# Reading a DRAM-transposed buffer in six pieces instead of two, and an earlier place for the matmuls that use it

### Which function is being tuned?

```python
def _L0_conv_ref(x, W1, b1, W2, b2, coef):
    xc = jnp.transpose(x, (0, 3, 1, 2))
    xu = _upsample_rfft(xc)                       # 64x64 -> 128x128, band-limited
    h = jnp.transpose(xu, (0, 2, 3, 1))
    h = h @ W1.T + b1                             # 96 -> 384 channels
    h = coef[:, 0] + coef[:, 1] * h + coef[:, 2] * (h * h)
    h = h @ W2.T + b2                             # 384 -> 96 channels
    hc = jnp.transpose(h, (0, 3, 1, 2))
    hl = _lpf_rfft(hc, cutoff=0.5)                # low-pass
    out = hl[:, :, ::2, ::2]                      # back to 64x64
    return jnp.transpose(out, (0, 2, 3, 1))

x = x + _L0_conv_ref(_gn(x), ...)                 # _gn: group norm over 32 groups
t = _to_tokens(x)
t = t + _L1_attn_ref(_ln_t(t), ...)
t = t + _L1_ffn_ref(_ln_t(t), ...)
```

### What does the change do?

The buffer `zt` and the matrix `down_h` are laid out by chunks of four blocks, so that `z` can be read in six pieces of 16 partitions, each as soon as its two columns_down results have been sent. The row downsampling moves from the fills behind blocks 7, 8, 11, 12, 15 and 16 to those behind blocks 5 to 10, and eight of the twelve column downsamplings to the fills that this leaves, behind blocks 11 to 18. The order of SyncE's program changes with it.

```diff
--- before.py
+++ after.py
@@ -33,7 +33,6 @@
 HALF = GRID // 2
 NB = GRID // RB
 CHUNK = 4
-PART = NB // 2
 
 
 def row_of(i, r):
@@ -57,7 +56,7 @@
             if piece < 3:
                 down_w[PIECE * place:PIECE * (place + 1), r, :] = down[PIECE * piece:PIECE * (piece + 1), :]
         for i in range(NB):
-            down_h[RB * PART * (i // PART) + PART * r + i % PART, :] = down[row_of(i, r), :]
+            down_h[RB * CHUNK * (i // CHUNK) + CHUNK * r + i % CHUNK, :] = down[row_of(i, r), :]
     return {"up": np.vstack([up, up]), "down_w": down_w, "down_h": down_h}
 
 
@@ -137,8 +136,9 @@
     GN_STEPS = 10
     GN_AT = 3, 4
     REORDER_AT, STATS_AT = 5, 7
-    DOWN_AT = {(CHUNK * (x // 2) + 5 + x % 2): x for x in range(ND)}
-    ROWS_AT = {7: 0, 8: 1, 11: 2, 12: 3, 15: 4, 16: 5}
+    DOWN_AT = {11: 0, 12: 1, 13: 2, 14: 3, 15: 4, 16: 5, 17: 6, 18: 7, 21: 8, 22: 9, NB + 1: 10, NB + 2: 11}
+    ROWS_AT = {5 + f: f for f in range(NR)}
+    CROWS = RB * CHUNK
 
     def fills_of(t, first):
 
@@ -229,7 +229,7 @@
         d_full, d_free = sem("d_full"), sem("d_free")
         r_full, r_free = sem("r_full"), sem("r_free")
         u_sent = [sem(f"u_sent{slot}") for slot in range(US)]
-        z_loaded = [sem(f"z_loaded{part}") for part in range(2)]
+        z_loaded = sem("z_loaded")
 
         PRE = [(up, k["up"]), (down_w, k["down_w"]), (down_h, k["down_h"]),
                (row_mean, k["row_mean"]), (image_mean, k["image_mean"]),
@@ -283,70 +283,56 @@
                 for half in range(2):
                     sp.dma_start(part(t1, p, b, half), res[SIDE * half:SIDE * (half + 1), :]).then_inc(t1_stored, 16)
 
-            def send(p, b, x, first):
+            def send(p, b, x):
 
                 n = 2 * p + b
-                if x % (ND // 2) == 0 and not first:
-                    sp.wait_ge(z_loaded[2 * x // ND], 16 * n)
+                sp.wait_ge(d_free, ND * n + x + 1)
+
+                sp.sem_inc(begun, 1)
+                for rp in range(2):
+                    at = CHUNK * C * (2 * (x % 2) + rp)
+                    sp.dma_start(zt[x // 2, :, at:at + CHUNK * C], u[SIDE * rp:SIDE * (rp + 1), x % US, :])                        .then_inc(u_sent[x % US], 16)
+
+            def load_z(p, b, k):
+
+                n = 2 * p + b
+                for x in (2 * k, 2 * k + 1):
+                    sp.wait_ge(u_sent[x % US], 32 * (ND // US * n + x // US + 1))
 
                     sp.sem_inc(begun, 1)
-                sp.wait_ge(d_free, ND * n + x + 1)
-
-                sp.sem_inc(begun, 1)
-                k = x // 2
-                for rp in range(2):
-                    r = 2 * (x % 2) + rp
-                    at = (PART * r + CHUNK * k % PART) * C
-                    sp.dma_start(zt[2 * x // ND, :, at:at + CHUNK * C], u[SIDE * rp:SIDE * (rp + 1), x % US, :])\
-                        .then_inc(u_sent[x % US], 16)
-
-            def load_z(p, b, half, first):
-
-                n = 2 * p + b
-                for slot in range(US):
-                    uses = len([x for x in range(ND // 2 * (half + 1)) if x % US == slot])
-                    sp.wait_ge(u_sent[slot], 32 * (ND // US * n + uses))
-
-                    sp.sem_inc(begun, 1)
+                sp.dma_start(z[CROWS * k:CROWS * (k + 1), :].rearrange("p (w c) -> p w c", c=C),
+                             zt[k, :, :].rearrange("w (p c) -> p w c", c=C)).then_inc(z_loaded, 16)
+
+            def image(p, b, par, first, more):
+
+                pp, pb_ = (p, 0) if b else (p - 1, 1)
                 if not first:
-                    sp.wait_ge(r_full, NR * n)
-
-                    sp.sem_inc(begun, 1)
-                at = RB * PART * half
-                sp.dma_start(z[at:at + RB * PART, :].rearrange("p (w c) -> p w c", c=C),
-                             zt[half, :, :].rearrange("w (p c) -> p w c", c=C)).then_inc(z_loaded[half], 16)
-
-            def image(p, b, par, first, more):
-
-                n = 2 * p + b
+                    for x in range(ND - 2, ND):
+                        send(pp, pb_, x)
+                    load_z(pp, pb_, ND // 2 - 1)
                 if b == 0 and more:
                     sp.wait_ge(xl_free, p + 1)
 
                     sp.sem_inc(begun, 1)
                     load_x(p + 1)
                 if not first:
-                    pp, pb_ = (p, 0) if b else (p - 1, 1)
-                    for x in range(ND - 2, ND):
-                        send(pp, pb_, x, False)
-                    load_z(pp, pb_, 1, b == 1 and isinstance(p, int) and p == 0)
-                for x in range(ND // 2):
-                    send(p, b, x, first)
-                if not first:
                     store(pp, pb_)
-                load_z(p, b, 0, first)
-                send(p, b, ND // 2, first)
-                send(p, b, ND // 2 + 1, first)
+                for x in range(2):
+                    send(p, b, x)
                 load_res(p, b, first)
-                for x in range(ND // 2 + 2, ND - 2):
-                    send(p, b, x, first)
+                for k in range(1, ND // 2):
+                    load_z(p, b, k - 1)
+                    if k < ND // 2 - 1:
+                        for x in (2 * k, 2 * k + 1):
+                            send(p, b, x)
 
             load_x(0)
             for tile, source in PRE:
                 sp.dma_start(full(tile), source).then_inc(loaded, 16)
             all_images(sp, image)
             for x in range(ND - 2, ND):
-                send(PAIRS - 1, 1, x, False)
-            load_z(PAIRS - 1, 1, 1, False)
+                send(PAIRS - 1, 1, x)
+            load_z(PAIRS - 1, 1, ND // 2 - 1)
             store(PAIRS - 1, 1)
             sp.wait_ge(t1_stored, 32 * IMAGES)
 
@@ -520,8 +506,7 @@
             def rows_down(n, f):
 
                 if f == 0:
-                    for half in range(2):
-                        pe.wait_ge(z_loaded[half], 16 * n + 16)
+                    pe.wait_ge(z_loaded, 8 * ND * n + 8 * ND)
                 for half in range(2):
                     at = RW * C * half + 512 * f
                     last = nc.tensor.matmul(pe_[SIDE * half:SIDE * (half + 1), :], down_h[:, :], z[:, at:at + 512],
@@ -1820,7 +1805,7 @@
 
 def program(nc, x, w, k, out):
     t1 = nc.dram_tensor("t1", (PAIRS, 128, ROW), F32).ap()
-    zt = nc.dram_tensor("zt", (2, SIDE, RB * PART * C), F32).ap()
+    zt = nc.dram_tensor("zt", (NB // CHUNK, SIDE, RB * CHUNK * C), F32).ap()
     rows = nc.dram_tensor("rows", (PAIRS, 128, SIDE * CH), F32).ap()
     cols = nc.dram_tensor("cols", (PAIRS, 2, 128, SLOTS * C), F32).ap()
     with nc.sbuf_tensor("inv1", [128, CH], F32) as inv1, nc.sbuf_tensor("inv2", [128, C], F32) as inv2:
```

### What does the profiler show before the change?

How to read it: one execution, slowest core, us unless ns; L and a number is a source line. 1 busy time by engine, 2 the same in 40 slices (tenths; PEclk the granted TensorE clock), 3 DMA queues, 4 the chain that set the end, 5 groups by cost and what they waited for, 6 DMA issues and landing times. The chain is left out here.

```text
span 3776.9 us, 125989 instructions
## 1 busy us (share of the span) xinstructions
PE 3308.4 (88%) x51544; PEld 2646.9 (70%) x51544; DVE 2548.6 (67%) x4519; ACT 2052.8 (54%) x3393; POOL 1366.0 (36%) x1402
## 2 busy tenths in 40 slices
PE   6999999989999899999995999969999986666666
PEld 5777777777777777777773777759999983333333
DVE  3646546545465465554552889858888878999997
ACT  3545455544554445554451555547677755666666
POOL 4424334233253343442331445400000005666665
PEclk9999999989999999999997999989999997888886
DMA  2333353244333432443325555356566547644441
GB/s 81 65 66 83 69 111 70 55 94 78 68 89 61 111 70 41 107 82 66 65 53 112 227 195 197 159 126 144 120 133 131 123 98 162 133 125 109 107 102 51
DMA packets 309990, 390.66 MB, mean 103 GB/s; under 512 B 181910, under 2 KB 273402, under 8 KB 304122
## 3 DMA queue, kind: packets, MB, share of 16 engines
q1 hardware_dynamic: 309498, 383.61, 43.0%
HBM read 219.97 MB, written 163.58 MB: 102 GB/s over the span
## 5 line engine op out<-in xcount | busy, mean ns | idle before, releaser
L636 ACT ACTIVATE c_lin<-c_ph,c_coef 128x384 f32<-128x384 f32 x1152 | 719.8, 670 | 661.3 <-PE c_ph L487 658.7
L736 DVE TENSOR_TENSOR c_s<-c_lin,c_ph 128x384 f32<-128x384 f32 x1152 | 638.8, 554 | 541.2 <-ACT c_lin L636 536.7
L502 PE MATMUL c_pv<-c_w,c_s 128*32 128x96 f32 x27648 | 682.2, 253 | 44.7 <-issue 44.6
L502 PEld LDWEIGHTS c_pv<-c_w,c_s 128*32 128x32 f32 x27648 | 592.4, 112 | 147.8 <-issue 147.6
L397 POOL CAST c_x_hi<-c_xn 96x384 fp32r<-96x384 f32 x384 | 193.6, 504 | 1212.4 <-ACT c_xn L628 1204.0
L482 PE MATMUL c_ph<-c_x_hi,c_w_hi 97*128 97x384 f32 x1152 | 433.7, 376 | 13.1 <-issue 11.7
L628 ACT ACTIVATE c_xn<-c_px,c_shift,c_rstd 96x384 f32<-96x384 f32 x384 | 254.2, 662 | 317.4 <-PE c_px L470 316.3
L487 PE MATMUL c_ph<-c_x_lo,c_w_hi 97*128 97x384 f32 x1152 | 395.8, 344 | 28.8 <-issue 28.7
L399 POOL TENSOR_TENSOR c_x_lo<-c_xn,c_x_hi 96x384 fp32r<-96x384 f32 x384 | 387.1, 1008 | 30.8
L483 PE MATMUL c_ph<-c_x_hi,c_w_lo 97*128 97x384 f32 x1152 | 392.9, 341 | 0.0
L482 PEld LDWEIGHTS c_ph<-c_x_hi,c_w_hi 97*128 97x128 f32 x1152 | 220.4, 191 | 217.6 <-issue 168.9
(11 more groups left out here) (128 smaller groups left out, 6036.5 us busy)
## 6 DMA issues: line engine op xcount, KB each, us to landing
rows<-r_seg SPq DMA_DIRECT2D x64, 768.0 KB, 3.2
m_a<-rows SPq DMA_DIRECT2D x32, 1536.0 KB, 18.3
zt<-c_u SPq DMA_DIRECT2D x384, 96.0 KB, 2.2
c_z<-zt SPq DMA_DIRECT2D x32, 1152.0 KB, 11.6
c_xl<-in_x SPq DMA_DIRECT2D x8, 3072.0 KB, 11.1
c_res<-in_x SPq DMA_DIRECT2D x32, 768.0 KB, 9.5
t<-c_res SPq DMA_DIRECT2D x32, 768.0 KB, 7.0
r_t<-t SPq DMA_DIRECT2D x32, 768.0 KB, 7.8
```

Source lines behind the costliest of these rows:

```text
L502: last = nc.tensor.matmul(pv[PIECE * place:PIECE * (place + 1), i % 2, C * r:C * (r + 1)], s[:, i % 2, m, at:at + PIECE], w2[:, m, :], sta ...
L636: nc.scalar.activation(lin[:, m, :], ph[:, m, 0:BN], ACT.Identity, bias=coef[:, m, 1:2], scale=coef[:, m, 2:3]).then_inc(lin_ready, 1)
L736: nc.vector.tensor_tensor(s[:, i % 2, m, :], lin[:, m, :], ph[:, m, 0:BN], ALU.mult).then_inc(h_free, 1)
```

### How fast was the old version?

| what | value |
|---|---|
| time, median of 3 runs | 3781.12 us (3778.95 to 3784.97) |
| the profiled execution | 3778.97 us, span 3776.9 us |
| TensorE busy in the span (matmul) | 3308.4 us, 88% |
| VectorE, ScalarE, GpSimd busy | 67%, 54%, 36% |
| last image, 1899 to 2021 us: TensorE busy, granted clock | 116.85 of 122.00 us, 0.97 |
| end of the convolution, 2026.7 to 2039.2 us: TensorE busy, granted clock | 0.00 of 12.50 us, 0.59 |

### Faster or slower?

The kernel now needs 1.4% more time.

The changed kernel takes 3837.43 us, the median of 4 runs (3829.61 to 3842.62), against 3783.05 us for the kernel before beside it: a ratio of 1.0142, 95% interval 1.0118 to 1.0165. It is slower by some 54 us.

A forecast was written before the change was run, and what follows sets the result against it. TensorE, busy for 96% of the last image, was taken to set the pace in the convolution. 3781 us plus 50 for six late loads, less 4 at the stage's end, gave 3827 us, range 3800 to 3850.

The forecast's parts named there:

- a transfer that it only moves in passing: SyncE's program: next pair's load, now behind the last sends and buffer read, delays block 6; 6 x 8.3 = 50 us.
- 7 us of waiting: First image of pairs two to seven: TensorE begins block 6 near 1579 instead of 1572.00, 7 us lost each.
- the lower clock: Behind the gap before block 6: perhaps 1 to 2 us more lost at a lower granted clock, in six images.
- the gain at the end: Convolution stage's end: a sixth instead of a half buffer to land, about 4 us back, once.
- The landing: Next pair's load: issued about 1564.3, 11.1 us to land plus 1 to 3 us behind the piece ahead, there at 1576.4 to 1578.4.
- The strongest counter-case: Convolution: GpSimd's reordering catches up before split blocks run out; only the end's 4 to 8 us count, 3775 us; faster: 0.06.
- The row downsampling behind block 5: Rows' earlier slots should cost nothing: block 5's fill came some 7 us after the last buffer read's issue.

### Why was the prediction right, point by point?

**The cause.** The prediction said that the change slows the kernel by way of a transfer that it only moves in passing, and this is what the runs show. In SyncE's program the load of the next pair (3072 KB) now stands behind the last two sends and the last buffer read instead of ahead of them. It is issued some 20 us later in the image and lands 14.0 us after that (median of the six); by then GpSimd has long stood at its first reordering copy, which reads it. GpSimd works in order, so the split for block 6 waits, and TensorE, which sets the pace, waits for the split: 6 times, 41.0 us together. The changed kernel with the load alone put back took 3786.43 us, and the kernel before with the load alone moved took 3859.2 us, against 3782.66 us for the kernel before beside them. With the load late but its first reader moved from block 5 to block 8 the kernel took 3783.49 us, so it is the wait that costs, not what the transfer collides with.

**The size.** Predicted were 7 us of waiting and 1 to 2 us at the lower clock in each of six images, 50 us, less 4 us at the end; 54 us were measured. The wait was 6.8 us each (41.0 / 6). The price of each was higher than that. The slowdown of 54.4 us and the 2.63 us gained at the stage's end make 57.0 us, 9.5 us for each wait; beside the changed kernel with the load put back, which has the same gain, it is (3837.43 - 3786.43) / 6 = 8.5 us. In the kernel before with the load moved it is (3859.2 - 3782.66) / 6 = 12.8 us for waits of 11.3 us. What lies on top is mostly the lower clock, and this term of the prediction was too small. From the starts of the blocks' first widening matmuls in the traces, block 5 of these six images (with the wait behind it) took on average 6.8 us longer than with the load put back, and block 6, which began at a granted clock of 0.50, 3.0 us longer (8.2 instead of 5.3 us). In the kernel before with the load moved the two took 11.3 and 3.0 us longer than in the kernel before. (Beside the run with the copies later block 6 is only 1.6 us longer, but there it took 6.7 us without any such wait.) So of the 8 us that the sum, 46 us, lacks to the 54, most is this term, 1.3 us in each image against 1.7 to 3.0 us by these figures, and 1.4 us the gain at the end; the wait itself was sized right. The landing was estimated at 11.1 us and 1 to 3 us more behind the piece ahead of it, and this held as well: 14.0 us.

**Why nothing made it up.** The strongest counter-case was that the engines would catch up. They did not. TensorE is busy for 93 to 96% of the windows of the convolution before, and the idle time that it has besides, put down to "issue", did not shrink to take the delay in: 100.0 us before, 101.3 us after. GpSimd's wait of 14.6 us (87.8 / 6) came down to 6.8 us at TensorE, and the seventh pair shows why. GpSimd stood still from 1603.97 to 1618.72 us. For the first 4.60 us of this, until 1608.57, the split's input was not there either, and TensorE had work until 1613.78. That lead is all the slack there was: the rest of the wait, the copy and the cast behind it left TensorE idle for 6.35 us.

**What the earlier rows need.** The row downsampling behind block 5 was said to find its buffer ready, and it did: TensorE waited for the buffer nowhere but at the very end. In the seventh pair's first image the last read was issued at 1603.84 us and the row downsampling began at 1612.70, 8.86 us later, while a read took 6.4 us to land (median).

**The gain at the end was mis-sized.** The prediction expected about 4 us back from the shorter last read; it was 2.63 us (an idle time of 12.59 us became 9.96 us; 10.0 us in the other two traces with six pieces, and 12.3 us in the other with two). A third of the bytes does not take a third of the time: the half buffer landed in 8.8 us and the sixth in 6.2 us. The DMA engines in the 10 us around each, before (2030 to 2040 us) and after (2086 to 2096 us), with packets, MB and their share of the 16 engines' time:

```profile
q1 hardware_dynamic: 3088, 1.18, 77.8%
```

```profile
q1 hardware_dynamic: 1276, 0.67, 51.8%
```

That is 0.778 x 160 us / 3088 = 40 ns of engine time for a packet before, and 0.518 x 160 us / 1276 = 65 ns after. Both reads move packets of one size, 384 bytes; the sixth writes to 16 partitions instead of 48 (the second window also holds some packets of the last sends; from 2088.6 to 2096 us, with 1040 packets and 54.0%, it is 61 ns). The Trainium skill, page "SBUF — State Buffer", section "Door 1: The DMA port swizzle", says that DMA bandwidth depends on how many of the 16 ports the partitions reach, and by its table the sixth's partitions 80 to 95 reach 4 ports and the half's 48 to 95 reach 12. The slower packets agree with it, but no run here varied the partitions alone, so this is argued and not shown.

**Is the rest of the change worth anything?** Without the wait the kernel is level with the kernel before: a ratio of 1.0014 (0.9999 to 1.0029) with the load put back, and 1.0001 (0.9991 to 1.0012) with the copies later. The 2.63 us of the end are 0.07% and lie inside the second interval, but the first leaves no room for a net gain of that size; that they reach the total was not shown.

### What carries over to other kernels?

When a change reorders one engine's program, list everything whose place moves, not only what the change is about; for each load find the first reader, and ask which engine that reader blocks and what stands behind it in that engine's order. A load that nobody waits for has a margin, and it can be read from the trace: landing time against the first reader's start. If a load must be late, moving its first reader behind the landing can be as good as moving the load (3783.49 against 3786.43 us here).

### What did the runs show of the hardware?

- A wait costs more than its length. After each of the six waits of 6.3 to 8.0 us the granted clock was 0.50 in the first 4 us, the lower of the two levels, and 1.00 again from 8 us on; the block behind the wait took 3.0 us longer than with the load put back. In all, each wait of 6.8 us cost 8.5 to 9.5 us.
- TensorE's idle time put down to "issue" (it waited for nothing that the profile shows) nearly kept its sum and changed its place: 100.0 us before (200 to 2005 us) and 101.3 us after (200 to 2045 us), and 95.4 to 115.8 us in the other three traces. In the traces of all three kernels that have the row downsampling at blocks 5 to 10, blocks 12 and 15 of the pairs' second images each take 4.3 to 5.2 us longer than before, on average, and blocks 18 to 21 together 8 to 9 us less; in the kernel that keeps the old blocks neither moves. What these gaps are the profile doesn't say, and no run tested it.
- Issuing a transfer can itself take SyncE long. In the kernel before with the load moved right behind the read of half a buffer, the load's issue in the seventh pair took 5.00 us; it took 0.36 us before, and 0.38 us behind the read of a sixth. What it waited for no run shows.
